# A two-stage decoder layer on one core: the second stage's head among the first's last steps, and the context's pieces later on ScalarE

## The chip, the cores and the metric

The kernel runs on one core of one Trainium2 chip. The metric is the device time of one execution in microseconds. Before the change: 1339.3 us, the median of 3 runs (1338.17 to 1339.48).

## What is computed

64 sequences of 128 positions and 128 features go through one layer: causal linear attention with 16 heads, cross attention to a context of 77 positions, and a sign-weight product. Each adds to its input.

```python
def _feature_map(x, proj):
    return jax.nn.elu(x @ proj) + 1.0
# attention: kv and ksum run along the sequence
kv = kv + kt[..., :, None] * vt[..., None, :]
ksum = ksum + kt
num = jnp.einsum('bhd,bhde->bhe', qt, kv)
den = jnp.einsum('bhd,bhd->bh', qt, ksum) + EPS
...
# cross attention: q from layernorm(latents), k and v from layernorm(context)
attn = jnp.einsum('bhnd,bhsd->bhns', q, k) * scale
attn = jnp.clip(attn, -11.0, 11.0)
attn = jax.nn.softmax(attn, axis=-1)
out = jnp.einsum('bhns,bhsd->bhnd', attn, v)
return out @ Wo + bo
...
x = x + _L0_attn_ref(_layernorm(x, axis=-1), ...)
x = x + _L0_xattn_ref(_layernorm(x, axis=-1), ctx_1024, ...)
x = x + _L0_ffn_ref(_layernorm(x, axis=-1), L0_ffn_weight)
```

## The kernel before

The sequences go four at a time, in 16 groups (`GB`, `NG`). Most products are made from a high and a low part of each operand, three matmuls for one: ScalarE copies a result out of PSUM as the high part, VectorE subtracts it for the low part.

The first stage (lines 249 to 882) is the linear attention, a block of its own. Per group it runs over eight pairs of heads, `p` from 0 to 7. TensorE's order in a pair is: query product of pair p+2 (`q_step`), output product of pair p-3 (`wo_step`), a value product (`v_half`), transposes of the output of pair p-2 (`ot_transposes`), key product of pair p+2 (`k_step`), then the 64-row `tiles`: values of this pair, scores of the next, values again. ScalarE makes the relu and exponential parts and the copies, GpSimd the sum `feature_q`, VectorE the key features, the causal mask (L768), the normalisation (L775 to L781, `a_on`) and the low parts. `tiles` waits for the sum of GpSimd, the mask and the normalisation of the pair before. In the last group the products for following pairs drop out, VectorE also makes the statistics of the context (pair 1) and of the latents (pair 3) of the second stage (`norm_factor`, L89 to L97), and after pair 7 come the leftover output steps, the last transposes and the residual. GpSimd normalises the first context and latents (L165, L171, L175) after its last pair.

The second stage (lines 893 to 1592) is a second block, and its SBUF tensors take the place of the first one's. Its head: transposes of the context, of the value weights (L1109) and of the latents, the first quarter's features `g_heads`, products of value and output weights (`w_products`, L1119), the context-value products (`vo_step`, L1101) and one value step. Then 16 groups, the 14 in the middle in a loop, with four quarters of four heads each, `q` from 0 to 3. TensorE's order in a quarter is: features of the next quarter for heads 0 and 1, scores of sequences 0 and 1, features of heads 2 and 3, scores 2 and 3, transposes of the probabilities of the quarter before (`pt_inner`), output product (`wo_step`), outer transposes in even quarters, values (`pv_step`), and a value step. The scores write PSUM banks in which the values of two quarters before stand, and so wait until VectorE's `ot_lo_step` (L1511) has read those.

All orders are written out by hand, and every engine works its list in order. In the third quarter (`q == 2`) ScalarE also makes the next group's context pieces, `ct_hi_step`: three activations (L1335, L1338, L1339) from the transposed context, ahead of the quarter's exponentials. VectorE's `ct_lo_step` (L1488, L1491) waits for them. Its list in that quarter is: residual, low parts of features 0 and 1, statistics for the sign product, low parts 2 and 3, `ct_lo_step`, `exp_sums` (clip L1519, sums L1521, reciprocal L1526), `ot_lo_step`.

## Time and profile before

| | us |
|---|---|
| median of 3 runs | 1339.3 |
| the profiled execution | 1338.7 |
| its span | 1337.0 |
| busy: TensorE / weight loads / VectorE / ScalarE / GpSimd | 1296.0 / 1079.7 / 1059.3 / 991.2 / 462.8 |

The stages meet at about 690 us. The page gives shares over the span, with both stages in one number. The views that show single stretches are the windows (busy time of each engine in a stretch, and the granted clock of TensorE), and the timeline (each instruction's start and length; in brackets the idle time of its engine just before it and who ended that). A matmul's end is modelled and overlaps the next one's start, so short waits of TensorE are better read from the distance between starts, and from the weight loads (PEld).

### The profile page before, as it was taken

The numbers are of one execution on the slowest core, as the hardware profiler recorded it, in microseconds if no ns is written. First come the engines' busy times: TensorE is split into PE (matmuls) and PEld (weight loads), VectorE is DVE, ScalarE is ACT, GpSimd is POOL, SyncE is SP. The second block draws the span as 40 slices with busy tenths as digits, with TensorE's granted clock in tenths as the row PEclk, the third lists the DMA queues.
The fourth block names the chain that finished last, engine by engine and source line by source line (L and its number), as shares of the span: only waits on it lengthen the run. The fifth ranks groups of instructions, "written<-read, shape, count | busy, mean of one in ns | idle before, by whom it ended". The sixth has DMA issues, their size and how long they took to land. (4 is left out here: it accounts for less than half of the span.)

```text
span 1337.0 us, 46770 instructions
## 1 busy us (share of the span) xinstructions
PE 1296.0 (97%) x18133; PEld 1079.7 (81%) x18133; DVE 1059.3 (79%) x2486; ACT 991.2 (74%) x2008; POOL 462.8 (35%) x462
## 2 busy tenths in 40 slices
PE   8899999999999999999978999999999999999995
PEld 7788888888888888888757888888888888888884
DVE  5887777787777777777746888898888888988874
ACT  6777777778777787777737787777777777777772
POOL 2222222222222222222224443535544434354431
PEclk9999999999999999999979999999999999999998
DMA  9300000000000000000000011100011111000110
GB/s 245 88 3 1 0 0 0 0 0 0 0 0 0 0 0 0 0 0 0 2 2 26 27 34 33 33 27 18 22 33 33 33 33 33 26 14 26 33 35 16
DMA packets 41825, 29.39 MB, mean 22 GB/s; under 512 B 3195, under 2 KB 36923, under 8 KB 41787
## 3 DMA queue, kind: packets, MB, share of 16 engines
q1 hardware_dynamic: 41627, 28.82, 7.8%
q8 instruction: 28, 0.46, 0.2%
q14 instruction: 10, 0.08, 0.0%
q10 hardware_dynamic: 160, 0.03, 0.0%
HBM read 17.83 MB, written 11.01 MB: 22 GB/s over the span
## 5 line engine op out<-in xcount | busy, mean ns | idle before, releaser
L730 POOL TENSOR_TENSOR a_fq<-a_e_q,a_r_q 128x512 f32<-128x512 f32 x128 | 164.8, 1287 | 465.5 <-ACT a_e_q L606 465.5
L1042 POOL TENSOR_TENSOR b_pm<-b_e,b_rsum 128x1024 f32<-128x1024 f32 x64 | 122.5, 1915 | 354.6 <-DVE b_rsum L1526 354.6
L768 DVE TENSOR_TENSOR a_am<-PS,causal 128x512 f32<-128x512 f32 x256 | 164.3, 684 | 29.0 <-PE PS L422 29.0
L603 ACT ACTIVATE a_r_q<-PS 128x512 f32<-128x512 f32 x128 | 76.7, 599 | 146.8 <-PE PS L350 146.8
L786 DVE TENSOR_TENSOR a_ot_lo<-PS,a_ot_hi 128x512 fp32r<-128x512 f32 x128 | 88.5, 691 | 92.2 <-ACT a_ot_hi L625 92.2
L430 PEld LDWEIGHTS PS<-a_v,a_am 64*64 64x64 f32 x6144 | 119.0, 134 | 48.6 <-issue 48.6
L430 PE MATMUL PS<-a_v,a_am 64*64 64x65 f32 x6144 | 142.9, 222 | 7.1 <-DVE a_on L781 2.9
L1504 DVE TENSOR_TENSOR b_g_lo<-PS,b_g_hi 128x308 fp32r<-128x308 f32 x256 | 110.8, 472 | 43.3 <-ACT b_g_hi L1330 43.3
L422 PE MATMUL PS<-a_fq,a_fk 64*64 64x128 f32 (+1 forms) x4096 | 109.7, 244 | 1.1 <-issue 1.1
L1369 ACT ACTIVATE b_e<-PS 128x308 f32<-128x308 f32 x256 | 107.1, 433 | 4.3 <-PE PS L1073 2.6
L1330 ACT ACTIVATE b_g_hi<-PS 128x308 fp32r<-128x308 f32 x256 | 103.9, 434 | 6.5 <-PE PS L1073 4.7
L1511 DVE TENSOR_TENSOR b_ot_lo<-PS,b_ot_hi 128x512 fp32r<-128x512 f32 x128 | 80.8, 673 | 26.4 <-ACT b_ot_hi L1330 26.4
L422 PEld LDWEIGHTS PS<-a_fq,a_fk 64*64 64x64 f32 x4096 | 98.9, 134 | 1.4 <-issue 1.3
L1521 DVE TENSOR_REDUCE b_sums<-b_e 128x16 f32<-128x1232 f32 x64 | 91.9, 1436 | 2.2
L781 DVE TENSOR_TENSOR a_on<-PS,a_rden 128x512 f32<-128x512 f32 x128 | 88.5, 691 | 5.7
L1330 ACT ACTIVATE b_ot_hi<-PS 128x512 fp32r<-128x512 f32 x128 | 69.5, 595 | 25.9 <-PE PS L1213 25.9
L763 DVE SCALAR_TENSOR_TENSOR a_fk<-a_e_k,a_r_k 128x512 f32<-128x512 f32 x128 | 88.4, 691 | 0.0
L625 ACT ACTIVATE a_ot_hi<-PS 128x512 fp32r<-128x512 f32 x128 | 75.5, 590 | 11.7 <-PE PS L481 11.7
L1071 PE MATMUL PS<-b_g_hi,b_lat_hi 128*128 128x308 f32 x256 | 81.5, 318 | 2.7 <-ACT b_e L1369 2.7
L606 ACT ACTIVATE a_e_q<-a_e_q 128x512 f32<-128x512 f32 x128 | 80.9, 632 | 4.1
L613 ACT ACTIVATE a_e_k<-PS 128x512 f32<-128x512 f32 x128 | 77.8, 608 | 0.0
L481 PEld LDWEIGHTS PS<-ident,a_on 128*128 128x128 f32 x512 | 63.5, 139 | 17.6 <-DVE a_on L781 0.5
(213 smaller groups left out, 3734.2 us busy)
## 6 DMA issues: line engine op xcount, KB each, us to landing
vo_there<-rawv SPq DMA_DIRECT2D x64, 104.0 KB
b_vo<-vo_there SPq DMA_DIRECT2D x32, 208.0 KB
CX<-in_ctx SPq DMA_DIRECT2D x1, 2464.0 KB
out_x<-X SPq DMA_DIRECT2D x16, 128.0 KB, 1.9
out_x<-X SPq DMA_DIRECT2D x32, 64.0 KB, 2.1
X<-in_x SPq DMA_DIRECT2D x2, 768.0 KB, 13.3
rawv<-in_L_attn_Wq SPq DMA_DIRECT2D x1, 512.0 KB, 3.6
rawo<-in_L_attn_Wk SPq DMA_DIRECT2D x1, 512.0 KB, 4.9
```

Of the source, the lines that this page charges most:

```text
L422: mm = pe.matmul(PS[S_HALVES[half], B_A + h, queries], fk[r, p % 2, keys], fq[r, p % 2, queries], start=True, stop=True)
L430: return pe.matmul(PS[S_HALVES[to], B_O + b % 2, at:at + HD + 1], am[S_HALVES[keys], p % 2, h, b, S_HALVES[queries]], v[S_HALVES[keys], b, ...
L730: pool.tensor_tensor(fq[:, p % 2], e_q[:], r_q[:], ALU.add).then_inc(fq_done, 1)
L763: dve.scalar_tensor_tensor(fk[:, p % 2], e_k[:], 1.0, r_k[:], ALU.min, ALU.add).then_inc(fk_done, 1)
L768: dve.tensor_tensor(am[:, p % 2, j].rearrange("k (c e) s -> k c e s", e=2), PS[:, B_A + j, :].rearrange("k (c e s) -> k c e s", e=2, s=S), ...
L781: dve.tensor_tensor(on[:, p % 2].rearrange("s e c h d -> s e (c h) d"), o[:, :, :, 0:HD], rden[:].broadcast_to([128, 2, GB, HD]), ALU.mult ...
L786: dve.tensor_tensor(ot_lo[:], PS[:, B_OT, :], ot_hi[:].bitcast(F32), ALU.subtract)\
L1042: pool.tensor_tensor(pm[:, q % 2].rearrange("s p i b c -> s (p i) b c"), keys, factor.broadcast_to([128, 2 * QH, 2, KM]), ALU.mult).then_i ...
L1330: act.activation(dst, src, ACT.Copy).then_inc(done, 1)
L1369: act.activation(e[:, q % 2, b // 2, :, b % 2, :], PS[:, P_S + b % 2, 0:QC].rearrange("s (i c) -> s i c", c=C), ACT.Exp, scale=SCALE)\
L1504: dve.tensor_tensor(g_lo[:, q % 2, :, c], PS[:, P_G + i % 2, 0:GC].rearrange("p (b c) -> p b c", c=C), g_hi[:, q % 2, :, c].bitcast(F32), ...
L1521: dve.reduce_sum(sums[:], rows, AX.X).then_inc(summed, 1)
```

## The change

- Both stages become one block. Instead of one block each, every engine's list of the first stage and that of the second are made by functions (`a_tensor`, `b_tensor` and so on), and the first stage's takes pieces of the second's head as arguments.
- Tensors that both stages use now share one space each (`w_space`, `x_space`, `f_space`, `fqk_space`, `wv_space`), since they live side by side; the second stage's PSUM banks are renumbered.
- In the last group of the first stage: GpSimd normalises the context after pair 3 and the latents after pair 5; TensorE transposes the context in pair 5, the value weights in pairs 6 and 7, the latents in pair 7; ScalarE and VectorE make their copies of these. The features, weight products and the value step stand between the leftover steps behind pair 7, the context-value products after the last transposes. VectorE's last normalisation now comes ahead of `ot_lo_step(U - 2)`.
- In the second stage's third quarter `ct_hi_step` moves from ahead of the exponentials to behind `pt_inner_ev`, the copies of the transposed probabilities.

The core of it, leading spaces left out where a block only moved:

```diff
             def a_tensor(pe, head_5, head_6, head_7, head_features, w_products, head_inner, head_outer):
...
+                        if last and p == 5:
+                            pe.wait_ge(misc_free, use(g, first, last, "end"))
+                            head_5()
+                        if last and p == 6:
+                            pe.wait_ge(ek_done, U)
+                            head_6()
+                        if last and p == 7:
+                            head_7()
...
                 group(NG - 1, False, True)
+                head_features((0, 1))
                 wo_step(NP - 3, U - 3)
                 ot_transposes(NP - 2, U - 2)
+                pe.wait_ge(wvt_ev, 2)
+                w_products(0)
+                pe.wait_ge(norm_done, U)
+                w_products(1)
+                w_products(2)
                 wo_step(NP - 2, U - 2)
                 ot_transposes(NP - 1, U - 1)
+                head_features((2, 3))
+                pe.wait_ge(wvo_ev, 1)
+                w_products(3)
                 wo_step(NP - 1, U - 1)
-                    fin_transposes(use(NG - 1, False, True, "end"), NG)
+                head_inner()
+                fin_transposes(use(NG - 1, False, True, "end"), NG, B_OT)
+                head_outer()
...
             def a_scalar(act, head_5, wv_t_step, head_7, head_features, w_vo_step, head_values):
...
+                head_features((0, 1))
                 ot_hi_step(U - 2)
+                w_vo_step(0)
+                w_vo_step(1)
+                w_vo_step(2)
                 ot_hi_step(U - 1)
+                head_features((2, 3))
+                w_vo_step(3)
                 acc_to_sbuf(NG)
+                head_values()
...
             def a_gpsimd(pool):
...
+                        if last and p == 3:
+                            norm_apply(pool, norm_ctx, CX[:, 0:GB, :], cn, C, 0, cn_ready)
+                        if last and p == 5:
+                            norm_apply(pool, norm_lat, X[:, 0:GB, :], ln_x, 128, 0, lnx_ready)
...
-                    norm_apply(pool, norm_ctx, CX[:, 0:GB, :], cn, C, 0, cn_ready)
-                    norm_apply(pool, norm_lat, X[:, 0:GB, :], ln_x, 128, 0, lnx_ready)
...
             def a_vector(dve, head_6, head_features, head_latent):
...
+                        if last and p == 6:
+                            head_6()
...
-                    ot_lo_step(U - 2)
                 normalise(NP - 1, U - 1, True)
+                ot_lo_step(U - 2)
+                head_features((0, 1))
+                head_latent()
                 ot_lo_step(U - 1)
-                    residual(NG - 1, NG)
+                head_features((2, 3))
+                residual(NG - 1, NG, B_OT)
...
             def b_tensor(pe):
...
+                def head_5():
+                    ct_transposes(1, None, B_MISC)
+                def head_6():
+                    wv_transposes(0)
+                def head_7():
+                    wv_transposes(1)
                     pe.wait_ge(ctn_ready, 1)
+                    lt_transposes(1, B_MISC)
...
+                def head_inner():
+                    pe.wait_ge(lat_done, 1)
+                    v_step(1, 0, ctn_hi, ctn_lo, None, B_MISC)
+                def head_outer():
                     pe.wait_ge(wvo_ev, 4)
                     vo_step(P_VB, 0)
                     vo_step(P_TB, 1)
                     pe.wait_ge(vb_ev, 1)
...
             def b_scalar(act):
...
-                            if q == 2 and not last:
-                                ct_hi_step(g + 2)
                             if not (first and q < 2):
                                 act.wait_ge(p_ready, 3 * (u - 1))
                             exp_part(q, u, (0, 1))
...
                             if previous:
                                 pt_inner_ev(u - 1)
+                        if q == 2 and not last:
+                            ct_hi_step(g + 2)
...
+                def head_values():
+                    v_ev(1, 0, 1, B_MISC, vb_ev)
+                    vo_ev(0, 2, P_VB, vb_ev)
+                    vo_ev(1, 3, P_TB, vb_ev)
                     act.wait_ge(ctn_ready, 1)
                     copy_over()
```

## Rows read from the trace of the kernel before

**Rows 1.** The page, part 1: busy time and share of each engine.
```profile
PE 1296.0 (97%) x18133; PEld 1079.7 (81%) x18133; DVE 1059.3 (79%) x2486; ACT 991.2 (74%) x2008; POOL 462.8 (35%) x462
```

**Rows 2.** Windows: stretch, length, busy of PE, PEld, DVE, ACT, POOL, granted clock, DMA.
```profile
680.00:690.00 10.00, 5.21 (x23) 3.22 (x24) 3.04 (x6) 1.79 (x3) 0.00 (x0) 0.87 0.00 1
690.00:700.00 10.00, 9.49 (x44) 8.46 (x43) 2.38 (x6) 5.13 (x11) 0.00 (x0) 0.50 0.01 2
```

**Rows 3.** Timeline of TensorE at the boundary: start, length, instruction [idle before, releaser].
```profile
665.19 0.69 PE L430 MATMUL PS<-a_v,a_am 64*64 64x65 f32 x32 [0.80 <-POOL a_fq L730]
...
674.63 0.69 PE L430 MATMUL PS<-a_v,a_am 64*64 64x65 f32 x32 [1.89 <-DVE a_on L781]
...
676.16 0.50 PE L348 MATMUL PS<-a_ot_hi,wo_hi 128*128 128x512 f32 x1
...
679.84 0.50 PE L348 MATMUL PS<-a_ot_hi,wo_hi 128*128 128x512 f32 x1
...
694.55 3.10 PE L1119 MATMUL PS<-rawo,b_e 64*128 64x128 f32 x16
...
703.13 1.93 PE L1101 MATMUL PS<-b_w_vo,b_cto 128*52 128x512 f32 x8 [0.78 <-ACT b_w_vo L1330]
...
707.33 0.41 PE L1071 MATMUL PS<-b_ct_hi,m_hi 128*128 128x308 f32 x1 [1.38 <-ACT b_ct_lo L1330]
```

**Rows 4.** Timeline of GpSimd in the first stage's last group.
```profile
658.72 1.28 POOL L730 TENSOR_TENSOR a_fq<-a_e_q,a_r_q 128x512 f32<-128x512 f32 x1 [4.46 <-ACT a_e_q L606]
...
670.79 1.02 POOL L165 TENSOR_TENSOR b_factor_ctx<-b_var_ctx,minus_half 77x4 f32<-77x4 f32 x1
...
672.97 1.30 POOL L175 TENSOR_TENSOR b_cn<-b_cn,b_factor_ctx 77x512 f32<-77x512 f32 x1
```

**Rows 5.** Timeline of VectorE there: latent statistics, and the normalised values of pair 3.
```profile
661.15 0.16 DVE L89 TENSOR_TENSOR m_sum<-st 128x4 f32<-128x4 f32 x1
...
664.14 0.69 DVE L781 TENSOR_TENSOR a_on<-PS,a_rden 128x512 f32<-128x512 f32 x1
```

**Rows 6.** Timelines of VectorE and GpSimd, second stage: small statistics steps beside GpSimd.
```profile
953.91 1.04 DVE L93 TENSOR_SCALAR b_mean_ffn<-m_sum 128x4 f32<-128x4 f32 x1
...
983.47 0.95 DVE L89 TENSOR_TENSOR m_sum<-st 128x4 f32<-128x4 f32 x1
...
983.37 1.04 POOL L175 TENSOR_TENSOR b_cn<-b_cn,b_factor_ctx 77x512 f32<-77x512 f32 x1
```

**Rows 7.** Timeline of TensorE in a third quarter of the second stage.
```profile
953.22 0.30 PE L1073 MATMUL PS<-b_ct_hi,m_lo 128*128 128x308 f32 x1
953.69 0.38 PE L1071 MATMUL PS<-b_g_hi,b_lat_hi 128*128 128x308 f32 x1 [0.17 <-ACT b_e L1369]
```

**Rows 8.** Timeline of the weight loads in the fourth quarter behind it.
```profile
960.73 0.19 PEld L1073 LDWEIGHTS PS<-b_ctn_hi,m_lo 128*128 128x128 f32 x1
961.00 0.19 PEld L1071 LDWEIGHTS PS<-b_g_hi,b_lat_hi 128*128 128x128 f32 x1
...
961.53 0.19 PEld L1071 LDWEIGHTS PS<-b_g_hi,b_lat_hi 128*128 128x128 f32 x1
```

**Rows 9.** Timeline of VectorE: output parts, next second quarter's start, next context part.
```profile
960.24 1.23 DVE L1511 TENSOR_TENSOR b_ot_lo<-PS,b_ot_hi 128x512 fp32r<-128x512 f32 x2
...
981.79 0.86 DVE L1504 TENSOR_TENSOR b_g_lo<-PS,b_g_hi 128x308 fp32r<-128x308 f32 x2 [0.83 <-ACT b_g_hi L1330]
...
995.15 0.52 DVE L1488 SCALAR_TENSOR_TENSOR b_cy<-PS,lnc_w_sb,b_ctn_hi 128x308 f32<-128x308 f32 x1
```

**Rows 10.** Timeline of ScalarE in the third quarters: outer copy, pieces, probability copies.
```profile
957.53 0.60 ACT L1330 ACTIVATE b_ptl<-PS 104x512 f32<-104x512 f32 x1 [1.19 <-PE PS L1201]
...
990.40 0.60 ACT L1335 ACTIVATE b_ctn_hi<-PS,lnc_b_sb,lnc_w_sb 128x308 fp32r<-128x308 f32 x1
...
991.15 0.39 ACT L1339 ACTIVATE b_cto<-PS,lnc_b_sb,lnc_w_sb 128x26 f32<-128x26 f32 x1
...
993.55 1.09 ACT L1330 ACTIVATE b_ptm<-PS 128x512 f32<-128x512 f32 x2
```

More of the change, by code:

```diff
@@ new lines, in group @@
+                            v_half(p - GB, 0, xtn_hi, xtn_lo, use(g, first, last, f"v{p}"))
+                        if not (first and p < 2):
+                            ot_transposes((p - 2) % NP, u - 2, first and p == 2)
+                        if two:
+                            k_step((p + 2) % NP, u + 2, hi, lo)
+                        if p == P_XT and not last:
+                            xt_transposes(g + 1, use(g, first, last, "xt"))
+                        if p == P_FIN and not first:
+                            fin_transposes(use(g, first, last, "fin"), g)
@@ new lines, in group @@
+                        if p == GB:
+                            pe.wait_ge(misc_free, use(g, first, last, "v3") + 1)
+                        tiles(p, u, True, one, first and p == 0)
+                pe.wait_ge(consts, 2)
+                for _ in range(N_WARM):
+                    pe.transpose(PS[:, 7, 0:128], ident, ident)
+                w_transposes(0)
+                w_transposes(1)
+                with_proj(0)
+                w_transposes(2)
+                w_transposes(3)
+                xt_transposes(0, None)
@@ new lines, in a_tensor @@
+                v_half(2, 0, xtn_hi, xtn_lo, None)
+                pe.wait_ge(misc_free, 2)
+                v_half(3, 0, xtn_hi, xtn_lo, None)
+                q_step(1, 1, xtn_hi, xtn_lo)
+                w_transposes(6)
+                w_transposes(7)
+                k_step(1, 1, xtn_hi, xtn_lo)
+                m_product(0)
+                m_product(1)
+                pe.wait_ge(exchanged_set, 1)
+                tiles(NP - 1, -1, False, True)
+                group(0, True, False)
+                with pe.Fori(1, NG - 1) as g:
+                    group(g, False, False)
@@ new lines, in b_sync, with store, put, fetch @@
+            def b_sync(sp):
+                def store(g, i):
+                    sp.wait_ge(misc2, i + 1)
+                    xs, to = X[:, bass.ts(g, GB), :], out[bass.ts(g, GB)]
+                    sp.dma_start(to[0:GB:2].rearrange("b s d -> s b d"), xs[:, 0:GB:2]).then_inc(x_out, 16)
+                    for here, there in (S_HALVES, S_HALVES[::-1]):
+                        sp.dma_start(to[1:GB:2, there].rearrange("b s d -> s b d"), xs[here, 1:GB:2]).then_inc(x_out, 16)
+                def put(c):
+                    for half in range(2):
+                        sp.dma_start(vo_there[half, :, c], vo_made[half * 64:half * 64 + GB * KO, c]).then_inc(vo_put, 16)
+                def fetch(half):
+                    sp.dma_start(vo[0:KO * HH, half], vo_there[half].rearrange("(b k) c i d -> (k c i) b d", k=KO))\
+                        .then_inc(v_in[half], 16)
+                def group(g, first, last):
+                    sp.wait_ge(vb_ev, 2 if first else 4 * g + 1)
+                    put(0)
+                    sp.wait_ge(vb_ev, 3 if first else 4 * g + 2)
+                    put(1)
+                    sp.wait_ge(vo_put, 64 * (g + 1))
+                    fetch(0)
+                    if not first:
+                        sp.wait_ge(out_mm, 2 * g)
+                    fetch(1)
+                    if not first:
+                        store(g - 1, m_use(g, first, last, "ff"))
+                group(0, True, False)
+                with sp.Fori(1, NG - 1) as g:
+                    group(g, False, False)
+                group(NG - 1, False, True)
+                store(NG - 1, M_END + 1)
+                sp.wait_ge(x_out, X_PARTS * NG)
```

1960 lines of the change are left out of this document (953 added, 1007 removed).

## The prediction

> **What bounds the kernel now.** I read the page first: TensorE is busy 97% of the span [rows 1], so time can only be lost where TensorE itself stands still. The windows show the one stretch where it does so for long: from 680 us on, where the first stage ends and the second begins, it is busy 5.21 of 10 us, and in the next 10 its granted clock is 0.50, the 1.2 GHz level, throughout [rows 2]. The timeline of TensorE there gives the terms. In the last two head pairs of the first stage it waits 1.89 us and more for VectorE's normalised values; from 679.84 only short steps are left, each waiting for a ScalarE or VectorE copy; a block ends; the second stage's head runs alone and at half clock; its first quarter starts at 707.33 after a last wait of 1.38 us [rows 3]. The timelines of the other engines come next, because they say what the moved work would collide with (GpSimd [rows 4], VectorE [rows 5]). Last come one group of the second stage on TensorE, its weight loads, VectorE and ScalarE [rows 7 to 10], for the second half of the change.
>
> **Part 1, the boundary.** I call 679.84 T0: from there to 707.33 the old kernel takes 27.5 us [rows 3].
>
> What the new order does after T0, on TensorE, by prices of these rows. Weights of a 308-column product follow each other by 0.14 us when nothing is waited for ([rows 7], 953.69 against 953.22 shows the gap when something is). Two pairs of feature products are 12 matmuls, 1.7 us. Three output steps at 0.7 to 0.8 us (676.16, three 512-column matmuls [rows 3]) are 2.2; two sets of four transposes at 0.5 are 1.0. The two weight products at 694.55 took 3.10 at half clock [rows 3], so four at full clock take 3.1. One value step costs what an output step does, 0.7; the last transposes 0.5; the two context-value products 1.9 (703.13 [rows 3]). Sum 11.1. The copies of ScalarE and VectorE lie under it: a ScalarE copy and a VectorE subtraction for each output step, 1.3 us together, against at least 1.5 us of other products placed between them; I find one wait of 0.1 us. One wait stays whole: the second stage's first quarter wants the context copied over, and ScalarE makes that copy after the second context-value copy, as in the old kernel, where TensorE waited 1.38 after its last product; the new last product is the one that is copied, so I take 1.5. T0 to the first quarter becomes 12.7 us: **27.5 - 12.7 = 14.8 us gained**. The context transposes, the weight transposes and the latent transposes go into pairs 5, 6 and 7 of the last group. In 6 and 7 they lie in TensorE's waits for VectorE (1.89 us and the like [rows 3]) and cost nothing; with that cover gone they would cost about 0.5 each. In pair 5 there is no such wait: 0.3 us, exposed. ScalarE and VectorE are idle for some us where their new pieces are put.
>
> What is given back ahead of T0. GpSimd now normalises the context right after its feature sum of pair 3, which ends at 658.72 + 1.28 = 660.0; the power takes 1.0, and the product begins 1.2 after its end and takes 1.3, with the subtraction between them [rows 4]: subtraction and product would hold about 661.0 to 662.0 and 662.1 to 663.3. VectorE makes the latent statistics just then: its small SBUF-to-SBUF steps begin at 661.15, 0.16 us each in the old kernel [rows 5]. In the second stage the same steps beside the same GpSimd operations took 0.95 and 1.04 instead of about 0.16, each ending with the GpSimd operation [rows 6]. So the first small step ends near 662.0 and a later one near 663.3; the chain that ended at 662.0 ends at 663.7, **+1.7 us**. The masks and the normalisation of pair 3 queue behind it on VectorE. The normalised values came at 664.83 [rows 5] and come at 666.5; TensorE's pair 4, which started at 665.19 after a wait for GpSimd [rows 3], starts at about 666.75, 1.55 later. The later pairs are bound by the same loop of masks and normalisation, so this stays; with the 0.3 of pair 5 it is 1.85. Bounds: nothing lost, if the small steps fall in the gaps, and 2.5, if three are held.
> The Trainium skill (SBUF — State Buffer, section "Who interferes with whom") says that the port pair which VectorE and GpSimd share is locked for a whole instruction by whichever starts first. By that rule a VectorE step that comes just ahead of GpSimd's product would hold GpSimd instead, VectorE would lose only the first 0.9 us, and the total would be 0.8 us lower; GpSimd's product at 672.97 took 1.30 against 1.04 [rows 4, 6], which agrees that either side can lose.
>
> Boundary: 14.8 - 1.85 = **13.0 us gained**.
>
> **Part 2, the context's pieces in the third quarter.** The old order makes them ahead of the exponentials. The first starts at 990.40, the third at 991.15 and takes 0.39 [rows 10]: 1.14 together. TensorE's later scores wait for the exponential: the matmul at 953.69 stands 0.47 behind the one before it, not 0.14, and is itself 0.38 long, not 0.30, as after every standstill [rows 7]: 0.33 and 0.08, some 0.40 us per group, 15 groups. Moved behind the two probability copies, the pieces fall into a ScalarE gap of 1.19 us [rows 10], which is about their length. So TensorE gains 0.40 in the third quarter.
>
> I hold that this gain is lost again in the fourth. There the scores wait for VectorE's subtractions of the output before last. The weight loads show it where the matmul rows hide it: loads follow each other by 0.14, but the first one of the scores comes at 961.00, 0.27 after the load before it, and the second score's at 961.53 [rows 8]; VectorE's two subtractions began at 960.24 there and take 1.23 for both [rows 9]. All 14 loop groups show the same two late loads. So TensorE has no slack left at this point. VectorE reaches it by a chain that starts at 981.79, released by a ScalarE copy of the second quarter's features [rows 9], and then runs 17 us with no idle time, up to the subtractions one group after those of 960.24. None of that chain hangs on what TensorE gains in the third quarter. TensorE will arrive 0.40 earlier and wait 0.40 more.
>
> The chain does hang on the pieces: VectorE's low part of the context waits for the third piece, and behind it in VectorE's queue are the clip, the sums, the reciprocals and those same subtractions. It started at 995.15 [rows 9]. The new time: the probability copies start 0.40 earlier, 993.55 - 0.40 = 993.15 [rows 10], take 1.09 and let the next copy start 0.1 ahead of their end, and the pieces take 1.14, so the third lands at 995.27 and VectorE starts at 995.30: **0.15 us later**, and with it the subtractions, the scores and the period. 14 x 0.15 = 2.1 us lost. Between -0.40 (no coupling) and +0.5 (ScalarE a copy later than I have it) the whole range is 14 x that: -5.6 to +7. I take +0.15, which is what the rows add up to. The first group has no such full VectorE queue; there I put 0.
>
> **The sum.** The profiled execution took 1338.7 (span 1337.0 and 1.7 around it), 0.6 under the median of 1339.3. 1338.7 - 13.0 + 2.1 = 1327.8; I say 1327.6.
>
> **Rivals.**
> A, the sum above, 0.64, with 1324.5 to 1330.5 for its own range (0.8 of the port collision, 1.5 of either sign in the tail).
> B, the loop gain is kept: VectorE is not what the scores wait for, or its chain shortens too. For: TensorE is 97% busy and the page names no VectorE wait of that size. Against: the late loads [rows 8]. 1338.7 - 13.0 - 15 x 0.40 = 1319.7. Chance 0.14.
> C, the clock falls all the same. For: it fell after TensorE had stood still for about half of 680 to 690, and TensorE's waits of 1.5 us and more there are not all gone [rows 2, 3]. Against: the new tail is 11 us of work in 12.7. Price: about 5 us of the tail's full-speed work run at half clock, as the head's did in 690 to 700, which doubles it: +5 us, 1332.5. Chance 0.10. The Trainium skill (TensorE: Matmul & The Clock Gate, "What's actually happening") says that the throttled state is the default and activity releases it, so filled waits speak for the full 2.4 GHz here. The trace agrees as far as it goes: busy 5.21 of 10 us came ahead of the 0.50.
> D, the loop loses more: ScalarE's pieces arrive 0.5 behind VectorE: 1338.7 - 13.0 + 7 = 1332.7. Chance 0.08.
> E, slower than before: the same wait at the same place, grown until VectorE's chain loses over 13.0 / 14 = 0.93 us in each group, which eats the boundary. That decides if the pieces land after 996.1 in the group of [rows 10], that is, if they fall behind the outer copy of 0.60 us that ends the ScalarE gap and something else of 0.2. At 1.1 us it gives 1338.7 - 13.0 + 15.4 = 1341.1. Against: their order in ScalarE's queue is fixed ahead of that copy. Chance 0.04.
>
> **How the numbers follow.** The likeliest is A: 1327.6. The range of 8 in 10 takes A, most of D and C, and B at its edge: 1319.5 to 1332.5. About 0.2% (2.7 us) is what a measurement of this kernel can tell from no change. A to D are faster by more than that; E is slower, or, near its break-even, the same: faster 0.95, same 0.03, slower 0.02.
>
> **What would show each step.** The windows of the last group's end should show the granted clock at 1.00 throughout, and 12 to 13 us from the last pair's values to the first quarter. VectorE's small statistics steps in pair 3 of the last group should show one or two of about 0.9 us. In the loop, the scores of the third quarter should follow at 0.14; the weight load of the fourth quarter's scores should be later against its predecessor than 0.27, by 0.4 to 0.6; VectorE should show a short idle time ahead of the low part of the context, released by ScalarE; and the group's period should be 38.3 to 38.6, not 37.9. A period of 37.9 makes B right, a stretch at 0.50 makes C right.

## The result, and the profile after

| | before | after |
|---|---|---|
| median | 1339.48 us (11 runs) | 1330.44 us (11 runs) |
| the profiled execution / its span | 1338.7 / 1337.0 | 1332.87 / 1331.0 |
| busy: TensorE / VectorE / ScalarE / GpSimd | [rows 1] | 1288.8 / 1061.0 / 998.4 / 462.1 |

The ratio is 0.9933 [0.9911, 0.9955]: faster by 9 us in the medians, by 6.0 in the spans of the two profiled executions. Two of the 11 runs of the changed kernel (1337.04 and 1339.54) and four of the old one's (1343.6 to 1346.14) lie apart above the rest, and neither profiled execution is one of those. The spans can be cut at points that both traces show. Each line is a difference of two starts, after against before:

| stretch | before | after | change | forecast |
|---|---|---|---|---|
| up to the values of the last group's pair 3 | 659.31 | 658.79 | -0.52 | 0 |
| from there to the last step of pair 7's values | 20.14 | 25.16 | **+5.02** | +1.85 |
| from there to the second stage's first quarter | 27.88 | 13.66 | -14.22 | -14.8 |
| from there to the outer transposes of the last group's first quarter | 593.89 | 596.21 | +2.32 | +2.1 |
| the rest | 35.78 | 37.18 | +1.40 | 0 |

The busy times of the page, in the first table, say as little about this as those of the old kernel [rows 1]. The -0.52 of the first line says nothing: in the executions listed below, pair 3's values start anywhere from 657.32 to 660.39.

**The tail behind pair 7.** TensorE's timeline at the boundary of the changed kernel, to be set beside [rows 3]:

```profile
658.79 0.70 PE L434 MATMUL PS<-a_v,a_am 64*64 64x65 f32 x32
...
666.36 0.69 PE L434 MATMUL PS<-a_v,a_am 64*64 64x65 f32 x32 [2.51 <-DVE a_on L817]
...
672.43 0.69 PE L434 MATMUL PS<-a_v,a_am 64*64 64x65 f32 x32
...
677.78 1.05 PE L434 MATMUL PS<-a_v,a_am 64*64 64x65 f32 x32 [1.97 <-issue]
678.53 1.58 PE L426 MATMUL PS<-fqk_space 64*64 64x128 f32 x32
...
683.95 0.46 PE L434 MATMUL PS<-a_v,a_am 64*64 64x65 f32 x16 [0.19 <-PE PS L434]
684.34 0.41 PE L1102 MATMUL PS<-x_space,m_hi 128*128 128x308 f32 x1
...
697.61 0.38 PE L1102 MATMUL PS<-x_space,m_hi 128*128 128x308 f32 x1 [1.44 <-ACT rawv L1376]
```

From 684.34 on TensorE works without a stop up to the context-value products, then waits 1.44 us for the context's copy, and the first quarter starts at 697.61: 13.27 us. Ahead of that, pair 4's values start 7.57 us after pair 3's, where [rows 3] and the 659.31 above give 5.88. Pairs 5 to 7 are stretched too, and matmuls are long there (L426 1.58 us for the 32 that take about 0.85).

**The clock ahead of the tail.** Windows of the changed kernel, columns as in [rows 2]; the granted clock is the third number from the end:

```profile
664.00:666.00 2.00, 0.00 (x0) 0.00 (x0) 1.93 (x6) 0.94 (x2) 0.41 (x1) 1.00 0.00 0
666.00:668.00 2.00, 1.64 (x80) 1.55 (x80) 1.37 (x3) 0.14 (x1) 0.00 (x0) 0.93 0.00 0
668.00:670.00 2.00, 2.00 (x8) 1.61 (x6) 1.97 (x5) 0.31 (x1) 0.00 (x0) 0.50 0.00 0
670.00:672.00 2.00, 2.00 (x10) 1.58 (x9) 0.72 (x2) 1.85 (x4) 0.49 (x1) 0.72 0.00 0
...
676.00:678.00 2.00, 0.22 (x13) 0.25 (x17) 1.93 (x5) 0.49 (x2) 0.00 (x0) 0.99 0.00 0
678.00:680.00 2.00, 2.00 (x70) 2.00 (x65) 0.99 (x3) 0.00 (x0) 0.00 (x0) 0.50 0.04 8
680.00:682.00 2.00, 2.00 (x28) 1.66 (x21) 1.74 (x5) 0.00 (x0) 0.00 (x0) 0.66 0.00 0
...
684.00:690.00 6.00, 6.00 (x61) 5.26 (x62) 3.76 (x8) 3.21 (x7) 0.00 (x0) 1.00 0.01 4
```

Twice the clock falls to 0.50 (the 1.2 GHz level), here each time soon after TensorE stood still for about 2 us or more and had begun again. In the tail, where the old kernel ran at 0.50, it is 1.00.

**Why pair 4 waits.** VectorE and GpSimd together, the timeline of the changed kernel in pairs 3 and 6 (before: [rows 4, 5]):

```profile
660.43 1.05 POOL L171 TENSOR_TENSOR b_cn<-CX,b_mean_ctx 77x512 f32<-77x512 f32 x1
660.63 0.87 DVE L89 TENSOR_TENSOR m_sum<-st 128x4 f32<-128x4 f32 x1
661.62 1.04 POOL L175 TENSOR_TENSOR b_cn<-b_cn,b_factor_ctx 77x512 f32<-77x512 f32 x1
661.69 1.00 DVE L93 TENSOR_SCALAR b_mean_lat<-m_sum 128x4 f32<-128x4 f32 x1
...
665.31 0.69 DVE L817 TENSOR_TENSOR a_on<-PS,a_rden 128x512 f32<-128x512 f32 x1
...
674.94 1.04 POOL L175 TENSOR_TENSOR b_ln_x<-b_ln_x,b_factor_lat 128x512 f32<-128x512 f32 x1
675.10 1.42 DVE L799 SCALAR_TENSOR_TENSOR fqk_space<-f_space 128x512 f32<-128x512 f32 x1
```

The two statistics steps end with GpSimd's two, at 661.50 and 662.69. The normalised values start at 665.31, against 664.14 in [rows 5], in an execution that is 0.52 earlier: 1.69 late. The two held steps make 1.54 of it (0.87 and 1.00 instead of 0.16 and 0.17); the key features behind them, 0.83 instead of 0.68 at 664.13, make the rest. In pair 6 a third step of VectorE is held (1.42 instead of 0.68).

**The loop.** Timeline of a group of the changed kernel: ScalarE's pieces and outer copy, VectorE's low part of this context and of the next group's, and TensorE's scores of the fourth quarter ([rows 7 to 10] before):

```profile
947.08 0.62 ACT L1381 ACTIVATE x_space<-PS,lnc_b_sb,lnc_w_sb 128x308 fp32r<-128x308 f32 x1
...
947.35 0.85 DVE L1554 TENSOR_TENSOR w_space<-PS,w_space 128x308 fp32r<-128x308 f32 x2
...
947.83 0.40 ACT L1385 ACTIVATE b_cto<-PS,lnc_b_sb,lnc_w_sb 128x26 f32<-128x26 f32 x1
948.26 0.54 DVE L1538 SCALAR_TENSOR_TENSOR b_cy<-PS,lnc_w_sb,x_space 128x308 f32<-128x308 f32 x1
948.38 0.60 ACT L1376 ACTIVATE b_ptl<-PS 104x512 f32<-104x512 f32 x1 [0.15 <-PE PS L1234]
...
951.56 0.19 PEld L1104 LDWEIGHTS PS<-x_space,m_lo 128*128 128x128 f32 x1
...
952.45 0.19 PEld L1102 LDWEIGHTS PS<-w_space 128*128 128x128 f32 x1 [0.70 <-issue]
952.48 0.38 PE L1102 MATMUL PS<-w_space 128*128 128x308 f32 x1 [0.48 <-DVE b_ot_lo L1561]
...
986.73 0.54 DVE L1538 SCALAR_TENSOR_TENSOR b_cy<-PS,lnc_w_sb,x_space 128x308 f32<-128x308 f32 x1
```

TensorE's wait of the third quarter is gone. In the fourth the scores wait 0.48 us for VectorE, and their first load comes 0.89 us after the one before it (952.45 - 951.56), not 0.27. ScalarE's gap of 1.19 is down to 0.15, and VectorE starts 0.03 behind the end of the third piece (947.83 + 0.40), 0.91 behind the start of its step before (947.35); in the old kernel these two starts are 0.77 apart. The period, start to start of VectorE's low part of the context, is 986.73 - 948.26 = 38.47; in the old kernel it was 38.32, in all groups alike. The list of TensorE's waits from 760 to 1290 us (waited for: us in total, times, longest), first of the old kernel, then of the changed one:

```profile
PE PS L1071 <- ACT b_e L1369: 2.3, 14, 0.2
```
```profile
PE PS L1102 <- DVE b_ot_lo L1561: 6.7, 14, 0.5
```

So the wait for ScalarE's exponentials, once in each of 14 groups, has been traded for one on VectorE.

### The profile page after: what moved, and what is told of

It is laid out like the page before. It is cut to its first block, busy times and chain, and to the rows that moved or that the text cites. A ratio compares the mean times of both kernels' runs of the same rounds, so it can differ in the third digit from the quotient of the medians.

```text
span 1331.0 us, 46763 instructions
## 1 busy us (share of the span) xinstructions
PE 1288.8 (97%) x18133; PEld 1077.3 (81%) x18133; DVE 1061.0 (80%) x2486; ACT 998.4 (75%) x2008; POOL 462.1 (35%) x462
## 4 chain that ended last, share of the span: by engine, by line
PE 84%; DVE 6%; issue 5%; ACT 3%; POOL 1%; DVEq 0%; POOLq 0%; ACTq 0%
PE PS L352 11%; PE PS L354 9%; PE PS L353 9%; PE PS L1102 8%; PE PS L434 8%; PE PS L1104 7%; PE PS L1103 7%; PE PS L426 6%; PE PS L485 4%; PE PS L1246 3%; PE PS L1226 3%; PE PS L1133 2%; DVE b_sums L1571 2%; PE PS L1167 2%; PE PS L1161 1%
## 5 line engine op out<-in xcount | busy, mean ns | idle before, releaser
L765 POOL TENSOR_TENSOR fqk_space<-f_space 128x512 f32<-128x512 f32 x128 | 164.5, 1285 | 464.2 <-ACT f_space L629 464.2
L626 ACT ACTIVATE f_space<-PS 128x512 f32<-128x512 f32 x128 | 76.7, 599 | 146.3 <-PE PS L354 146.3
L1554 DVE TENSOR_TENSOR w_space<-PS,w_space 128x308 fp32r<-128x308 f32 x256 | 110.5, 471 | 33.7 <-ACT w_space L1376 33.6
L352 PE MATMUL PS<-x_space,w_space 128*128 128x512 f32 x256 | 124.6, 487 | 0.4 <-ACT f_space L627 0.3
L426 PE MATMUL PS<-fqk_space 64*64 64x128 f32 (+1 forms) x4096 | 110.5, 245 | 1.4 <-issue 1.4
L1376 ACT ACTIVATE w_space<-PS 128x308 fp32r<-128x308 f32 x256 | 104.5, 430 | 7.0 <-PE PS L1104 3.8
L354 PE MATMUL PS<-x_space,w_space 128*128 128x512 f32 x256 | 101.7, 397 | 0.0
L426 PEld LDWEIGHTS PS<-fqk_space 64*64 64x64 f32 x4096 | 99.7, 135 | 1.7 <-issue 1.5
L353 PE MATMUL PS<-x_space,w_space 128*128 128x512 f32 x256 | 100.9, 394 | 0.0
L799 DVE SCALAR_TENSOR_TENSOR fqk_space<-f_space 128x512 f32<-128x512 f32 x128 | 89.1, 696 | 0.0
L1102 PE MATMUL PS<-w_space 128*128 128x308 f32 x256 | 80.8, 316 | 7.2 <-DVE b_ot_lo L1561 7.1
L1102 PE MATMUL PS<-x_space,m_hi 128*128 128x308 f32 x256 | 83.1, 325 | 2.7 <-ACT rawv L1376 1.4
```

Of the source, the lines that this page charges most:

```text
L352: pe.matmul(dst, w_hi, x_hi, start=start, stop=False)
L353: pe.matmul(dst, w_hi, x_lo, start=False, stop=False)
L354: return pe.matmul(dst, w_lo, x_hi, start=False, stop=stop)
L426: mm = pe.matmul(PS[S_HALVES[half], B_A + h, queries], fk[r, p % 2, keys], fq[r, p % 2, queries], start=True, stop=True)
L765: pool.tensor_tensor(fq[:, p % 2], e_q[:], r_q[:], ALU.add).then_inc(fq_done, 1)
L1102: pe.matmul(dst, w_hi, x_hi, start=start, stop=False)
```

## The experiments

The theory after the result: (1) GpSimd's context normalisation, moved beside VectorE's statistics, delays pair 4 by about 1.5 us, and the longer wait of TensorE becomes the occasion for the clock to fall, which costs the rest of the 5.02; (2) in the loop VectorE's list sets the period, so that the later pieces can only cost. Rivals: the clock falls for other reasons, or the lost time is not the clock's; and TensorE sets the period.

All profiled executions (line numbers of kernels with added lines are up to 14 higher), with the same differences of starts as above (P3 to L: pair 3's values to the last step of pair 7's; L to Q: from there to the first quarter; loop: from there to the last group's outer transposes). "Wait" is TensorE's wait ahead of pair 4's values; the last two columns say whether the clock fell behind a wait of pairs 4 to 6, and behind the wait of 1.98 us in the second stage's last group.

| kernel | wait | P3 to L | L to Q | period | loop | fall in pairs 4 to 6 | fall at 1.98 |
|---|---|---|---|---|---|---|---|
| before | 0.80 | 20.14 | 27.88 | 38.32 | 593.89 | no | no |
| pieces moved alone | 0.81 | 20.15 | 31.86 | 38.49 | 596.45 | no | yes |
| after | 2.51 | 25.16 | 13.66 | 38.47 | 596.21 | two | yes |
| after, again | 2.52 | 23.36 | 13.62 | 38.47 | 596.23 | one | yes |
| pieces in old place | 2.51 | 23.23 | 13.67 | 38.30 | 593.33 | one | yes |
| pieces in the middle | 2.51 | 21.86 | 13.67 | 38.33 | 593.65 | no | yes |
| middle, split | 2.51 | 23.39 | 13.66 | 37.92 | 587.93 | one | no |
| context after pair 2 | 1.00 | 20.37 | 13.67 | 38.46 | 596.05 | no | no |
| both earlier | 0.99 | 20.36 | 13.62 | 38.46 | 596.11 | no | yes |
| waits filled | 0.77 | 21.84 | 13.66 | 38.46 | 596.12 | no | yes |
| both cures | 0.85 | 20.32 | 13.67 | 37.92 | 587.98 | no | no |
| both cures, again | 0.82 | 20.16 | 13.66 | 37.93 | 588.06 | no | yes |
| both cures, end filled | 0.84 | 20.18 | 13.66 | 37.92 | 588.03 | no | wait filled, no |

### The boundary

**Context normalisation one pair earlier.**

```diff
-                        if last and p == 3:
+                        if last and p == 2:
                             norm_apply(pool, norm_ctx, CX[:, 0:GB, :], cn, C, 0, cn_ready)
```

> The changed kernel, with GpSimd's context normalisation of the last group behind pair 2 in place of pair 3, so that it no longer lies beside VectorE's latent statistics. Theory A (collision first, clock second): L89 and L93 of VectorE take 0.16 again, TensorE's wait ahead of pair 4's values goes from 2.51 to about 0.85 us, the granted clock stays at 1.00 from 662 to 672, and the stretch from the masks of pair 3 to the last pair's values, 29.0 us in the changed kernel and 24.0 in the old one, becomes about 26 (1.7 from the wait, 1.3 from the clock). Theory B (the clock falls in pair 5 for another reason than that wait): the wait shrinks, the clock falls to 0.50 between 666 and 672 all the same, the stretch becomes about 27.3. Total 1328 to 1330 by either.

Measured: 1326.05 us in one run. Both statistics steps take 0.17. TensorE's timeline and a window of this kernel:

```profile
664.45 0.70 PE L434 MATMUL PS<-a_v,a_am 64*64 64x65 f32 x32 [1.00 <-POOL fqk_space L765]
...
673.94 0.69 PE L434 MATMUL PS<-a_v,a_am 64*64 64x65 f32 x32 [1.24 <-issue]
```
```profile
668.00:670.00 2.00, 1.96 (x50) 1.60 (x53) 1.50 (x3) 1.97 (x5) 1.19 (x1) 1.00 0.00 0
```

The wait is 1.00, the clock 1.00 throughout, and P3 to L is 4.79 us shorter than in the changed kernel, not 3: the second fall and the held step of pair 6 went too. The total, too, lies below the 1328 to 1330 expected, but it is a single run. Theory A.

**The same, and the latents one pair earlier.**

```diff
-                        if last and p == 5:
+                        if last and p == 4:
+                            pool.wait_ge(fin_done, NG - 1)
                             norm_apply(pool, norm_lat, X[:, 0:GB, :], ln_x, 128, 0, lnx_ready)
```

> As the one before, and GpSimd's latent normalisation of the last group behind pair 4 in place of pair 5 (with a wait for the last transposes of the sum, whose buffer it reuses), so that VectorE's feature step for pair 7 is not held (1.42 against 0.68 to 0.9) and pair 6's wait of 1.97 us becomes about 1.4. Theory A: no fall of the granted clock between pair 3 and the last pair's values, the stretch from pair 3's masks to the last pair's values is 24.5 to 25 us against 29.0, and the total some 4 us below the changed kernel's: about 1326.5. Theory B (clock falls whatever the waits): the stretch is 27 or more, the total within 2 us of the changed kernel's.

Measured: 1328.14 us (5 runs), ratio 0.9913 [0.9881, 0.9945]. No fall ahead of the tail, P3 to L 20.36, as theory A has it, but that is what the kernel before it has: the second move is worth nothing, and the total is 1.6 above what was expected of it. Pair 6's wait is 1.24 there and 1.23 here. The held feature step shows in only one of the seven executions with the latents behind pair 5, that of the changed kernel. There it cost 0.74 (pair 5's values to pair 6's are 5.35 apart, 4.61 in the second execution below). A first fall of the clock went before it, but three other executions have such a fall without a held step, so why GpSimd came first there is open.

**Useless work in the two waits.** This leaves VectorE and GpSimd as they are and takes only TensorE's standing still away: `fin_transposes` gets `times=5` in the last group, and the first `wv_transposes` is made four times.

```diff
-                    for b in range(GB):
+                    for b in list(range(GB)) * times:
                         mm = pe.transpose(PS[:, bank, b * S:(b + 1) * S], acc_sb[:, b * S:(b + 1) * S], ident)
...
-                    for k in range(4):
+                    for k in list(range(4)) * (1 if c else 4):
                         at = (4 * c + k) * 128
```

> The changed kernel with useless work in TensorE's two long waits and nothing else: in the last group the transposes of the sum in pair 4 are made five times, the first weight transposes in pair 6 four times, to the same places. VectorE and GpSimd do the same as before. Theory A (the two falls of the clock ahead of the last pair's values come from TensorE standing still for 2.51 and 1.97 us): the granted clock stays at 1.00 through pairs 4 to 7, the waits go down by what is filled in, the stretch from pair 3's masks to the last pair's values goes from 29.0 to about 26 (3.1 us of clock given back, the 1.66 of the collision kept), the total about 3 us below the changed kernel's: 1327.5. Theory B (the 3.1 us are more waiting or more work in pairs 5 to 7, not the clock): the stretch stays at 29, or grows by the filled-in work.

Measured: 1329.05 us (4 runs), ratio 0.9901 [0.9869, 0.9932]. The clock is 1.00 in every window of pairs 4 to 7, and P3 to L is 21.84: 3.32 less than in the changed kernel, 1.5 more than without the collision. These are theory A's sizes (3.1 and 1.66). By itself this execution doesn't tell the filling from luck, since "pieces in the middle" below has the unfilled wait of 2.51, no fall, and 21.86. And in pair 6 VectorE's step wasn't held here, so that the wait filled there stood for 1.24 and not for 1.97.

**The changed kernel again.**

> The changed kernel itself, a second time, for a comparison on the same chip. Theory A (the clock falls in the last group because TensorE stands still for about 2.5 us ahead of pair 4's values): the granted clock falls to 0.50 somewhere between 664 and 672 again, with the same wait of 2.5 us ahead of it; whether a second fall follows in pair 6 is open. If it stays at 1.00 through the whole stretch behind the same wait, the fall is a matter of chance with the wait as its occasion. The total is 1328.5 to 1332 either way.

Measured: 1332.87 us (12 runs), ratio 0.9945 [0.9923, 0.9967]. One fall this time, at 666 to 670, and none in pair 6 (P3 to L 23.36). The total lies above the expected 1328.5 to 1332; the profiled execution took 1330.67 and doesn't show why. Whether the clock falls behind one and the same wait is then a matter of chance, as "pieces in the middle" shows best: ahead of the tail its program is that of the changed kernel, it has the wait, and nothing follows:

```profile
665.92 0.69 PE L434 MATMUL PS<-a_v,a_am 64*64 64x65 f32 x32 [2.51 <-DVE a_on L817]
```
```profile
666.00:668.00 2.00, 2.00 (x82) 1.87 (x83) 1.36 (x4) 0.00 (x0) 0.00 (x0) 1.00 0.00 0
668.00:670.00 2.00, 1.96 (x11) 1.41 (x10) 1.93 (x6) 1.50 (x3) 0.00 (x0) 1.00 0.00 0
```

Its P3 to L of 21.86 gives the sizes. Against "context after pair 2" (20.37) the collision costs 1.49. The context's transposes and the rest cost 20.37 - 20.14 = 0.23. One fall costs 23.36 - 21.86 = 1.5 (1.4 and 1.5 in the other two executions with one). Two, with the held step between them, cost 25.16 - 21.86 = 3.3. The fall followed the wait of 2.5 us in 4 of 5 executions, and in none of the 8 that lack it.

### The loop

**Pieces back in the old place**, in the joint block.

```diff
+                        if q == 2 and not last:
+                            ct_hi_step(g + 2)
                         if not (first and q < 2):
                             act.wait_ge(p_ready, 3 * (u - 1))
...
                             pt_inner_ev(u - 1)
-                        if q == 2 and not last:
-                            ct_hi_step(g + 2)
```

> The changed kernel with ScalarE's three pieces of the context back in their old place ahead of the third quarter's exponentials: the new block without the second part of the change. Theory A (the later pieces cost VectorE 0.145 us in each group and give TensorE nothing): the period of VectorE's low part of the context is 38.32 against 38.465, the total about 2 us below the changed kernel's, 1328.4. Theory B (the later pieces are a gain of TensorE's that something else hides): the period is 38.5 to 38.9, the total 1 to 6 us above the changed kernel's.

Measured: 1328.65 us (4 runs), ratio 0.9898 [0.9867, 0.9929]; period 38.30, loop 593.33. Theory A: half the change, the joint block alone, has a loop that is 2.9 us shorter than the whole change's.

**Pieces moved alone**, in the old kernel.

```diff
-                            if q == 2 and not last:
-                                ct_hi_step(g + 2)
...
                             if previous:
                                 pt_inner_ev(u - 1)
+                            if q == 2 and not last:
+                                ct_hi_step(g + 2)
```

> The old kernel with the second part of the change alone: ScalarE's three pieces of the context behind the two probability copies of the third quarter, two blocks as before. Theory A: the period is 38.47 in place of 38.32, as in the changed kernel, the stretch of the second stage from its first quarter to the last group's first outer transposes grows from 593.9 to about 596.2 us, and the total is about 2 us above the old kernel's (ratio 1.0015). Theory B (the move is a gain when it stands alone, and only the joint block makes it a loss): the period is 37.9, the total 6 us below.

Measured: 1342.88 us (10 runs), ratio 1.0014 [0.9995, 1.0032]. The interval reaches no change, so the trace decides: VectorE's low part of the context follows itself by 38.44 to 38.52 and the loop takes 596.45, 2.56 more than in the old kernel. Theory A. The trace shows one thing more: with the old boundary unchanged, L to Q is 31.86 instead of 27.88, since the clock stayed at 0.50 for longer (the context-value products take 3.66 us at 704.90, against 1.93 in [rows 3]). This execution took 1347.01, 4.1 more than the median, and this stretch alone accounts for 4.0.

**Pieces in the middle.** Behind the last exponentials and ahead of the probability copies neither TensorE's third quarter nor VectorE has to wait for them.

```diff
                         exp_part(q, u, (2, 3))
+                        if q == 2 and not last:
+                            ct_hi_step(g + 2)
                         n = NV * g
```

> The changed kernel with ScalarE's three pieces of the context between their old and their new place: behind the third quarter's last exponentials, ahead of the two probability copies. So TensorE's wait in the third quarter is gone as in the change, and VectorE gets the pieces about a microsecond earlier than in the change. Theory A (VectorE's own queue, full from the second quarter on, sets the group's period; the change gains nothing in the loop because TensorE is not the limit there): the period of VectorE's low part of the context is 38.3, no less than in the old kernel, and the fourth quarter's scores wait about 0.4 us for the subtractions. Theory B (TensorE is the limit, and only the lateness of the pieces hid its gain): the period is 37.9.

Measured: 1326.55 us in one run; period 38.33. TensorE's timeline in the fourth quarter, and VectorE's low part of the context in two groups of this kernel:

```profile
947.29 0.38 PE L1102 MATMUL PS<-w_space 128*128 128x308 f32 x1 [0.34 <-DVE b_ot_lo L1561]
```
```profile
943.09 0.52 DVE L1538 SCALAR_TENSOR_TENSOR b_cy<-PS,lnc_w_sb,x_space 128x308 f32<-128x308 f32 x1
...
981.42 0.52 DVE L1538 SCALAR_TENSOR_TENSOR b_cy<-PS,lnc_w_sb,x_space 128x308 f32<-128x308 f32 x1
```

TensorE has got its 0.40 us and waits 0.34 one quarter later. The place of the pieces can't shorten the group: theory A.

**The same with a shorter list for VectorE.** The statistics' small steps go behind the low parts of features 2 and 3.

```diff
-                            factor_ffn(dve, g - 1, n if last else n + 2)
+                            norm_stats(dve, lambda k: X[:, (g - 1) * GB + k, :], 128)
...
                             g_lo_part((q + 1) % NQ, QH * (u + 1), (2, 3))
+                        if q == 2 and not first:
+                            norm_var(dve, norm_ffn, 128, n if last else n + 2, 1.0, EPS_OUT)
```

> As the one before, and VectorE's small statistics steps of the last normalisation (L89 to L97 in the third quarter, of which GpSimd's multiplication holds one or two for about 0.9 us) are moved behind the low parts of features 2 and 3, which then don't wait behind them; nothing is left out. Theory A (VectorE's chain sets the period): it gets shorter by what the held steps lose less, 0.3 to 0.5 us, and the period is 37.8 to 38.0, the total 6 to 7 us below the changed kernel's, some 1323. Theory B (TensorE, 97% busy, sets the period and VectorE's chain follows it): the period stays within 0.05 of 38.3.

Measured: 1321.09 us (4 runs), ratio 0.9879 [0.9834, 0.9924]; the period is 37.92:

```profile
940.21 0.57 DVE L89 TENSOR_TENSOR m_sum<-st 128x4 f32<-128x4 f32 x1
...
940.96 1.00 DVE L93 TENSOR_SCALAR b_mean_ffn<-m_sum 128x4 f32<-128x4 f32 x1
...
942.23 0.54 DVE L1543 SCALAR_TENSOR_TENSOR b_cy<-PS,lnc_w_sb,x_space 128x308 f32<-128x308 f32 x1
...
945.66 1.23 DVE L1566 TENSOR_TENSOR b_ot_lo<-PS,b_ot_hi 128x512 fp32r<-128x512 f32 x2
...
967.21 0.86 DVE L1559 TENSOR_TENSOR w_space<-PS,w_space 128x308 fp32r<-128x308 f32 x2 [0.81 <-ACT w_space L1381]
...
980.16 0.54 DVE L1543 SCALAR_TENSOR_TENSOR b_cy<-PS,lnc_w_sb,x_space 128x308 f32<-128x308 f32 x1
...
983.59 1.23 DVE L1566 TENSOR_TENSOR b_ot_lo<-PS,b_ot_hi 128x512 fp32r<-128x512 f32 x2
```
```profile
946.42 0.19 PEld L1107 LDWEIGHTS PS<-w_space 128*128 128x128 f32 x1
```

In the changed kernel GpSimd held two steps there for 1.08 and 1.01 us, here for 0.57 and 1.00: 0.5 less. The period falls by 0.41. VectorE's list did set the period, and it still does. The loop can be cut at two points: VectorE's start behind ScalarE's copy in the second quarter (967.21) and its subtractions in the third (945.66 and 983.59). From the first to the second it is 983.59 - 967.21 = 16.38, against 16.78 in the old kernel, 16.93 in the changed one and 16.79 with the pieces in the middle. The way back, over TensorE and ScalarE, is 967.21 - 945.66 = 21.55, and between 21.51 and 21.56 in all four kernels. So each difference of the period lies in VectorE's part. From 930 to 975 us no bracket of TensorE shows a wait, but the scores' first weight load comes 0.76 behind the start of the subtractions, as in [rows 8, 9], and 0.33 behind the load before it (946.09): TensorE still waits a little there. That 37.92 is also the figure of the forecast's rival B, 38.32 - 0.40, is a coincidence.

### Both cures

**Together:** the edits of "both earlier" and of "middle, split".

> Both cures in one kernel: GpSimd's context and latent normalisation behind pairs 2 and 4 of the last group (no fall of the clock ahead of the last pair's values), ScalarE's pieces in the middle place and VectorE's statistics steps split. If both theories hold the gains add up: 4.5 us of the boundary and 6 to 7 of the loop below the changed kernel's, some 1319 to 1320. If the loop's theory falls: 1324 to 1326.

> The kernel with both cures a second time, beside the next one on the same chip. Its program has no wait of 2 us left ahead of the first stage's end, so by theory A the clock stays at 1.00 there again; in the last group of the second stage the wait of 1.98 us for VectorE's low part is left, and a fall behind it, which the runs so far show in six executions of ten, is open. 1318.5 to 1321.

Measured: 1319.36 us (5 runs), ratio 0.9841 [0.9814, 0.9869], and 1320.61 (4 runs), 0.9857 [0.9834, 0.988]. The gains add up.

**With the waits of the kernel's end filled:**

```diff
+                    def busy(times):
+                        for _ in range(times):
+                            pe.transpose(PS[:, P_G, 0:128], ident, ident)
+                    busy(16)
                     wo_step(NQ - 2, U - 1)
...
                     fin_transposes(NG)
+                    busy(38)
                     ft_transposes(NG, M_END)
+                    busy(10)
                     ffn(M_END, M_END + 1)
```

> Both cures, and useless transposes of the identity into a bank that is free by then, in TensorE's waits of the kernel's end: 16 in the wait of 1.98 us of the last group's end, 38 in the wait of 4.8 us for the last normalisation, 10 in the wait of 1.5 us that follows. Nothing that the other engines do changes. Theory A (a standing TensorE is the occasion for the clock's falls): the granted clock stays at 1.00 up to the last product; the last transposes of the normalised rows take 0.6 instead of 1.11, the eight last sign products 1.0 instead of 1.75 us, and the total is 1.3 us below the kernel without them, more where that one's clock falls in the last group too. Theory B (the clock falls at the kernel's end for another reason, or the useless work comes in the way): still 0.50 there, or no less time.

Measured: 1316.67 us (5 runs), ratio 0.9831 [0.9807, 0.9856], beside 1320.61 without. The end on TensorE's timeline, first without, then with the filling:

```profile
1309.01 1.12 PE L1173 MATMUL PS<-ident,rawo 128*128 128x128 f32 x4 [4.82 <-DVE rawo L1537]
1311.63 0.45 PE L1203 MATMUL PS<-sign_t,x_space 128*128 128x128 f32 x1 [1.50 <-DVE b_ft_lo L1592]
...
1313.15 0.41 PE L1204 MATMUL PS<-sign_t,b_ft_lo 128*128 128x128 f32 x1
```
```profile
1300.99 4.31 PE L1371 MATMUL PS<-ident 128*128 128x128 f32 x38
1305.97 0.66 PE L1173 MATMUL PS<-ident,rawo 128*128 128x128 f32 x4 [0.67 <-DVE rawo L1545]
...
1308.14 0.30 PE L1203 MATMUL PS<-sign_t,x_space 128*128 128x128 f32 x1 [0.41 <-DVE b_ft_lo L1600]
...
1308.94 0.28 PE L1204 MATMUL PS<-sign_t,b_ft_lo 128*128 128x128 f32 x1
```

The transposes take 0.66 instead of 1.12, and the eight sign products start over 0.80 us instead of 1.52. From the last group's outer transposes to the end it is 34.41 us (1313.6 - 1279.19) instead of 36.94 (1318.0 - 1281.06): 2.53 less, of which some 1.2 is the fall behind the 1.98 us that the other execution had. In these two executions another 1.9 us lies ahead of pair 3, where nothing differs, so the 3.9 us between the medians are more than the filling can claim. Theory A; this is the fastest version.

## Why the prediction was right, and where it was wrong

- **The tail behind pair 7**: right. 13.27 us against 12.7. The wait for the copy is 1.44 (1.5 forecast), the clock 1.00. The work is 11.83 instead of 11.1, spread over the feature products (1.97, not 1.7), the output steps (2.33, not 2.2), the weight products (3.28, not 3.1) and the value step (0.85, not 0.7).
- **What is given back ahead of it**: the term that was mis-sized. Forecast 1.85, measured 5.02. The mechanism named for it was right in kind and size: GpSimd holds two statistics steps, 1.49 us (forecast 1.55), and 0.23 for the transposes (0.3). That is the 1.72 of the execution in which the clock stayed up. What failed is the step "the granted clock at 1.00 throughout": the wait that this collision lengthens, from 0.80 to 2.51 us, was followed by a fall of the clock in 4 of 5 executions, for 1.4 to 3.3 us (the 3.3 with a second fall and a held step). The forecast carried the delay on to the later pairs and stopped there; it asked what the clock would do in the tail, not in the wait that it had itself made longer. It also read pair 7's wait as 1.89 or more; it is 1.00, which covered the transposes all the same (pair 6's values to pair 7's are 3.94 apart in the old kernel and in the second execution of the changed one).
- **Rival C** was this mechanism at the wrong place: it put the fall in the tail, at 5 us.
- **The third quarter's wait goes and comes back in the fourth**: right. The first load is 0.89 us behind its predecessor, 0.62 more than before, just over the 0.4 to 0.6 of the forecast.
- **The pieces land 0.15 later for VectorE**: right. The period grew by 0.145, the loop by 2.32 us (forecast 2.1); VectorE's step starts 0.91 instead of 0.77 behind the one before it, and its part of the loop takes 16.93 instead of 16.78, with the way back unchanged. The edit undone and the edit alone both show it. Rival B's 37.9 came only with a shorter VectorE list, and rivals D and E ask for delays of 0.5 and over 0.93 that no run shows.
- **The kernel's end**: the forecast had no line for it. 1.40 us of the difference between the two profiled executions lie there, from a fall behind a wait of 1.98 us that both kernels have and that shows in 8 of 12 executions that have it, one of the two with the old boundary among them. It belongs to neither kernel.
- **The total**: 1330.44 against 1327.6. One fall ahead of the tail (1.5), the tail's 0.6 and the loop's 0.2 would make 2.3 of the 2.8. The first measurement lies inside the forecast's range, 1319.5 to 1332.5, and the second, 1332.87, just above it. So that the total came out inside is in part luck, while the tail and the loop came out by their terms.

## What to carry to other kernels

When a moved step lengthens a wait of TensorE, price what the clock does behind that wait as well as the wait, since here 1.5 us of collision brought another 1.4 to 3.3 in four executions of five; and where the wait can't be shortened, work of no use in it can hold the clock, as it did at the kernel's end. A wait that is taken from an engine at 97% is a gain only if no other engine's list closes the same loop: the period has to be followed round, and here it closed in VectorE's, and the order of a few 0.16 us steps there was worth 0.4 us a group. Executions of one kernel differ by whole falls of the clock (1.2 to 1.6 us each here) and by how long a fall lasts (4.0 us in the old tail), so one profiled execution shows a difference of that size only if the same stretches are compared in several.

## What the hardware showed beyond that

**The clock's fall is a chance event with a wait as its occasion.** Behind 2.5 us it fell in 4 of 5 executions and behind 1.98 in 8 of 12. It did not behind the old kernel's 1.89 us ahead of pair 6's values [rows 3] (2 executions), behind the 1.24 us that most of the others have there, or in the three places where a wait of about 2 us or more was filled with transposes (2.51, 1.98 and 4.82 us unfilled). The last of these is the clearest: unfilled, the clock fell there in all 12 executions. A single long wait is not needed: in the old kernel's tail the clock fell at 687.4, and at 686.1 with the pieces moved alone, and no wait ahead of it in the tail is longer than 1.41 us. Nor does the fall need TensorE to begin again: in "pieces in old place" the clock is at 0.50 from 666.2 on, and TensorE starts at 666.50. The Trainium skill (TensorE: Matmul & The Clock Gate, "What's actually happening") says that activity is judged over a window that runs on its own and is not reset when a kernel starts. That the same wait has two outcomes agrees with it.

**The engine that starts first holds the other.** In pair 6 of the changed kernel GpSimd's product started at 674.94 and VectorE's feature step at 675.10, and VectorE took 1.42 us instead of 0.68. In the second execution VectorE started first, and GpSimd's product took longer:

```profile
675.04 0.68 DVE L799 SCALAR_TENSOR_TENSOR fqk_space<-f_space 128x512 f32<-128x512 f32 x1
675.31 1.31 POOL L175 TENSOR_TENSOR b_ln_x<-b_ln_x,b_factor_lat 128x512 f32<-128x512 f32 x1
```

The Trainium skill (SBUF — State Buffer, "Who interferes with whom") puts it so: "Issue order, not op shape, decides who blocks." These two executions agree. In pair 3 GpSimd was first both times, so the 0.8 us that the forecast allowed for the other order was not to be had.
